# Quantising split between GpSimd and VectorE, and the order of three small steps in the group loop

## The edit

Of a piece's seven quantising steps VectorE does the first three; GpSimd does the last four, with a counter of its own (`level_step`), before it enters the group loop. The sums of squares come after the gate projection of slot 1, ahead of the output products, and go to bank `pT` instead of `pG`; the variance is taken ahead of `y_and_gate(1)`, and the root is taken ahead of that slot's `gacc` step. The scan for a pair of slots is done at the end of the odd slot before it (for pair 0: ahead of `y_and_gate(0)`), and its rows are loaded accordingly.

```diff
@@ sync @@
-                    sp.wait_ge(quant_step, 6 * (i - 2) + 2)
+                    sp.wait_ge(quant_step, 3 * (i - 2) + 2)
...
-                    if s % 2 == 0 and not (is_at(g, 0) and s == 0):
-                        if is_at(g, GROUPS) and s == 0:
+                    if s == 0 and not is_at(g, 0):
+                        if is_at(g, GROUPS):
                             sp.wait_ge(dat_out, 32)
-                        load_rows(s // 2)
+                        load_rows(0)
...
+                    if s % 2 and s < SLOTS - 1:
+                        load_rows((s + 1) // 2)
@@ gpsimd @@
+            for i in range(PIECES):
+                q, (d, z) = qq[:, i % 2, :], (dz[:, i % 2, w, :] for w in range(2))
+                pool.wait_ge(quant_step, 3 * (i + 1))
+                nc.gpsimd.tensor_tensor(q, q, z, ALU.add).then_inc(level_step, 1)
+                pool.wait_ge(level_step, 3 * i + 1)
+                nc.gpsimd.tensor_scalar(q, q, 0.0, float(LEVELS - 1), ALU.max, ALU.min).then_inc(level_step, 1)
+                pool.wait_ge(level_step, 3 * i + 2)
+                nc.gpsimd.tensor_tensor(q, q, z, ALU.subtract).then_inc(level_step, 1)
+                pool.wait_ge(level_step, 3 * i + 3)
+                nc.gpsimd.tensor_tensor(q, q, d, ALU.mult).then_inc(q_done, 1)
...
+                    if s == 1 and not is_at(g, 0):
+                        root(g)
                     pool.wait_ge(gsq_done, n)
...
-                    if s == 1 and not is_at(g, 0):
-                        root(g)
@@ tensor @@
                     def gate_projection():
...
-                        if s == 2:
-                            wait(pe, var_read, g)
                     def turn_x():
                         pe.wait_ge(xs_done, n)
+                        if s == 2:
+                            wait(pe, var_read, g)
...
                     def square_sums():
                         wait(pe, gacc_done, SLOTS * g)
-                        if own:
-                            pe.wait_ge(gate_done, n + 1)
+                        pe.wait_ge(xt_done, n if own else n - 1)
                         for j in range(HT):
-                            mm = pe.matmul(pG[:, j:j + 1], gacc[:, j * P:(j + 1) * P], ones[:, 0:1],
+                            mm = pe.matmul(pT[:, j:j + 1], gacc[:, j * P:(j + 1) * P], ones[:, 0:1],
...
                             gate_projection()
+                            if s == 1 and not first:
+                                square_sums()
...
-                        if s == 1 and not first:
+                        if s == 1 and not own:
                             square_sums()
@@ vector @@
             def quantise(i, step):
...
-                elif step == 2:
+                else:
                     ins = nc.vector.tensor_scalar(q, q, ROUND, ROUND, ALU.add, ALU.subtract)
-                elif step == 3:
-                    ins = nc.vector.tensor_tensor(q, q, z, ALU.add)
-                elif step == 4:
-                    ins = nc.vector.tensor_scalar(q, q, 0.0, float(LEVELS - 1), ALU.max, ALU.min)
-                elif step == 5:
-                    ins = nc.vector.tensor_tensor(q, q, z, ALU.subtract)
-                else:
-                    nc.vector.tensor_tensor(q, q, d, ALU.mult).then_inc(q_done, 1)
-                    return
...
                 j, step = i - 1 - (g < LATE), (g - LATE) % LG
-                if j >= 0 and step < LG - 1:
+                if j >= 0 and step < 3:
                     quantise(j, step)
-                elif j >= 1:
+                elif j >= 1 and step == LG - 1:
                     take_low(j - 1)
...
                         if not first:
+                            sum_falls(0)
                             y_and_gate(s, n)
...
-                    if s and s % 2 == 0:
-                        sum_falls(s // 2)
...
+                    if s == 1 and not first:
+                        take_variance()
                     if s > 0:
                         y_and_gate(s, n)
...
                         if not first:
-                            sum_falls(0)
                             scores(0)
-                    if s == 1 and not first:
-                        take_variance()
                     if not (first and s < 1):
                         g_low(s, n)
+                    if s % 2 and s < SLOTS - 1:
+                        sum_falls((s + 1) // 2)
```

More of the change, by code:

```diff
@@ L243, in build @@
             sem("abs_done"), sem("look_done"), sem("mask_done"), sem("over_done"), sem("act_mask"), sem("lookup_done"), sem("dz_done"), sem("quant_step"))
+        level_step = sem("level_step")
         dve_chain, act_chain = sem("dve_chain"), sem("act_chain")
@@ L1154, in quantise @@
             def quantise(i, step):
-                q, x, (d, z) = qq[:, i % 2, :], xq[:, i % 2, :], (dz[:, i % 2, w, :] for w in range(2))
+                q, x, d = qq[:, i % 2, :], xq[:, i % 2, :], dz[:, i % 2, 0, :]
                 if step:
-                    dve.wait_ge(quant_step, 6 * i + step)
+                    dve.wait_ge(quant_step, 3 * i + step)
                 if step == 0:
@@ L1301, in take_variance @@
                     dve.wait_ge(v_done, g)
-                    nc.vector.tensor_scalar(v4[:, :], pG[:, 0:HT], 1.0 / GS, EPS, ALU.mult, ALU.add).then_inc(var_read, 1)
+                    nc.vector.tensor_scalar(v4[:, :], pT[:, 0:HT], 1.0 / GS, EPS, ALU.mult, ALU.add).then_inc(var_read, 1)
                 def scale_and_add():
```

## What the kernel has to compute

```python
# quantise: threshold, step d and zero point zp are looked up for every element
x_quant = clip(round(x / d) + zp, 0, 31)
x_dequant = where(gi == G, 0, (x_quant - zp) * d)
# block
proj = x_dequant @ in_proj_w.T                   # gate, x, B, C, dt
xBC = silu(conv1d(xBC) + conv_b)                 # 4 taps along the tokens
cum = cumsum(dt * A)                             # within a sequence of 32
scores = (C B^T) * exp(cum_i - cum_j) * dt       # per head, lower triangle
y = scores @ x + D * x
g = y * silu(gate)
g = g * rsqrt(mean(g * g, over the group) + eps) # 8 groups of 1024 channels
x = x + (g * norm_w) @ out_w.T
```

## Where the time went without the edit

| what | value |
|---|---|
| median of 3 runs | 1861.62 us |
| the profiled execution, its own time | 1860.69 us |
| its span in the trace | 1858.8 us |
| TensorE busy | 1759.0 us (95%) |
| VectorE busy | 1382.0 us (74%) |
| ScalarE busy | 1096.2 us (59%) |
| GpSimd busy | 587.3 us (32%) |
| chain that ended last | PE 77%, DVE 11%, issue 5%, ACT 3%, POOL 2% |
| one 128x512 subtraction on GpSimd (L461), x256 | 1469 ns mean |
| granted TensorE clock, mean | 0.986 |

### One profiled run, no edit

How to read it: one execution, slowest core, us unless ns; L and a number is a source line. 1 busy time by engine, 2 the same in 40 slices (tenths; PEclk the granted TensorE clock), 3 DMA queues, 4 the chain that set the end, 5 groups by cost and what they waited for, 6 DMA issues and landing times.

```text
span 1858.8 us, 31486 instructions
## 1 busy us (share of the span) xinstructions
PE 1759.0 (95%) x11072; PEld 1380.7 (74%) x11072; DVE 1382.0 (74%) x1756; ACT 1096.2 (59%) x1611; POOL 587.3 (32%) x420
## 2 busy tenths in 40 slices
PE   6896789999999999999999999999999999889998
PEld 3445667777787777777777777777778787668887
DVE  6896587877777777777777777777877777648774
ACT  6864456666667666666576766666666667542111
POOL 0001233343334343434344434343343434300000
PEclk9997899999999999999999999999999999999999
DMA  7313233333324242433334334333332334321000
GB/s 177 84 24 121 79 97 103 91 102 91 102 91 110 85 134 81 122 91 101 103 93 147 114 85 129 89 105 102 91 102 91 102 91 116 98 86 42 11 11 17
DMA packets 100239, 172.45 MB, mean 93 GB/s; under 512 B 15152, under 2 KB 48176, under 8 KB 99936
## 3 DMA queue, kind: packets, MB, share of 16 engines
q1 hardware_dynamic: 99616, 169.73, 31.6%
q0 software_dynamic: 576, 2.10, 0.3%
HBM read 152.37 MB, written 2.62 MB: 83 GB/s over the span
## 4 chain that ended last, share of the span: by engine, by line
PE 77%; DVE 11%; issue 5%; ACT 3%; POOL 2%; DMA 1%; SPq 0%; DVEq 0%; POOLq 0%; ACTq 0%
PE ps_O L509 8%; PE ps_O L510 8%; PE ps_O L511 8%; PE ps_Y L620 7%; PE ps_X L509 7%; PE ps_X L511 6%; PE ps_X L510 6%; PE ps_G L511 6%; PE ps_G L509 6%; PE ps_G L510 5%; PE ps_T L605 2%; DVE acc L1309 2%; DVE gl L1112 2%; DVE fall L1331 1%; DVE mk L1151 1%
## 5 line engine op out<-in xcount | busy, mean ns | idle before, releaser
L461 POOL TENSOR_TENSOR wl_<-wraw,wh 128x512 fp32r<-128x512 f32 x256 | 370.7, 1469 | 406.4 <-ACT wh L839 406.4
L473 POOL TENSOR_TENSOR gacc<-gacc,gsq 128x512 f32<-128x512 f32 x112 | 172.6, 1541 | 538.2 <-ACT gsq L1019 538.2
L1266 DVE SCALAR_TENSOR_TENSOR xc<-ps_X,wo,xc 128x496 f32<-128x496 f32 (+2 forms) x384 | 275.4, 717 | 63.6 <-ACT xc L970 54.1
L509 PE MATMUL ps_X<-xh,wh 128*128 128x512 f32 x512 | 217.0, 424 | 12.6 <-DVE xc L1266 12.6
L509 PE MATMUL ps_O<-woh,gh 128*128 128x512 f32 x512 | 204.2, 399 | 25.9 <-DVE gl L1112 15.9
L1016 ACT ACTIVATE gh<-gg 128x512 fp32r<-128x512 f32 x128 | 80.6, 630 | 228.6 <-DVE gg L1286 228.6
L509 PE MATMUL ps_G<-xh,wh 128*128 128x512 f32 x512 | 210.6, 411 | 0.0
L511 PE MATMUL ps_X<-xh,wl_ 128*128 128x512 f32 x512 | 204.1, 399 | 0.0
L510 PE MATMUL ps_X<-xl,wh 128*128 128x512 f32 x512 | 203.4, 397 | 0.0
L510 PE MATMUL ps_O<-wol,gh 128*128 128x512 f32 x512 | 201.1, 393 | 0.0
L511 PE MATMUL ps_G<-xh,wl_ 128*128 128x512 f32 x512 | 200.8, 392 | 0.0
(11 more groups left out here) (303 smaller groups left out, 3633.3 us busy)
## 6 DMA issues: line engine op xcount, KB each, us to landing
wraw<-in_w_raw SPq DMA_DIRECT2D x130, 512.0 KB, 3.6
wo<-in_w_out SPq DMA_DIRECT2D x130, 259.5 KB, 3.7
da_rows<-row_store SPq DMA_DIRECT2D x256, 64.0 KB, 3.2
bd<-sco SPq DMA_DIRECT2D x256, 64.0 KB, 2.0
wbc<-in_w_bc SPq DMA_DIRECT2D x17, 517.0 KB, 6.0
xr<-in_x_cols SPq DMA_DIRECT2D x32, 256.0 KB, 6.2
stage<-in_w SPq DMA_DIRECT2D x4, 896.0 KB, 5.0
stage<-in_w2t SPq DMA_DIRECT2D x4, 896.0 KB, 5.3
```

Source lines behind the costliest of these rows:

```text
L461: nc.gpsimd.tensor_tensor(wl_[:, b1, cols], wraw[:, b1, cols], wh[:, b1, cols].bitcast(F32), ALU.subtract).then_inc(wl_done, 1)
L473: nc.gpsimd.tensor_tensor(gacc[:, :], gacc[:, :], src, ALU.add).then_inc(gacc_done, 1)
L509: pe.matmul(dst, sh, mh, start=(start and i == 0), stop=False)
L1266: ins = nc.vector.scalar_tensor_tensor(out=d[:, :, k:], in0=src[:, :, :L - k], scalar=w[:, CK - 1 - k:CK - k], in1=d[:, :, k:], op0=ALU.mu ...
```

## A guess before measuring

The prediction took TensorE to set the group loop's pace, idle only at group changes. From 1861.6 us it took 2.4 (loop) and 2 (first stage), added 3 (last piece): 1860 us, no change, between 1850 and 1869 us.

## Measured

The edit cost 1.8% of the run time.

The changed kernel takes 1895.45 us (median of 4 runs, 1890.99 to 1897.29) against 1861.66 us before (4 runs): a ratio of 1.0179, 95% interval 1.0159 to 1.0200. It is slower by 33.8 us, beyond my range of 1850 to 1869 us. The profiled execution took 1890.99 us with a span of 1889.3 us.

The account below looks back on a forecast made before the run.

Parts of the forecast that it names:

- The scan fits in slot 1: Group change, slot 1: the scan fills VectorE's 1.93 us wait for the root; scaling ends 0.16 us earlier, -2.4 us over 15 groups.
- A duration of 1.2 to 1.6 us for that scan: Slot 1 of a group change: time VectorE was expected to need for the scan just before it scales.
- it moves more than it shrinks: TensorE's stall at a group change: scaling ends about 0.4 us earlier after y, only 0.16 us earlier in all.
- The sums of squares ahead of the output and y products: Slot 1 of a group change: 0.92 us of TensorE work now stands first and pushes those products 0.24 us later.
- the way to a faster kernel: Group changes: both TensorE waits vanish, 19 us, if the scan fits without delaying scaling; 1845 us; faster by over 0.2%: chance 0.32.
- the other terms: Outside the group changes: -2 us over the first stage and +3 us for the last piece's quantising.
- The first wait: Slot 1 of group changes: TensorE's 15 waits for the gated value's low part, 9.3 us, should go.
- The first stage gains 2 us: First stage: VectorE loses four steps of 0.43 to 0.69 us a piece, estimated at -2 us over the stage.
- the last piece costs 3 us: End of quantising: four steps take some 5.5 us on GpSimd against 2.6 us on VectorE, holding up later work: +3 us.
- the way to a slower kernel: First stage: VectorE masks slowed beside GpSimd lose 1 us per piece; 1868 us; slower by over 0.2%: chance 0.27.

## Review

### Why the prediction was wrong

The prediction was 1860 us, no change; measured were 1895.45 us, 33.8 us slower. **The main cause is that the scan for the second pair of slots was put in slot 1, ahead of the scaling of the finished group's output products, where its rows had not yet landed.** With only the scans and their row transfers moved the kernel took 1885.92 us, 24.1 us more than before; with the quantising as before and all the loop changes, but those rows asked for a slot earlier, it took 1861.75 us, against 1885.62 us without that. The split of the quantising alone cost another 11.6 us.

Point by point:

- *The scan fits in slot 1 in the 1.93 us in which VectorE had waited for the root; -2.4 us in all.* This step failed. I costed the scan's duration and not the arrival of its input. SyncE works in order: the row requests stand behind the spreading of the scores, which waits for the scores of slot 0, and behind three weight transfers. They were issued at 757.80 us and landed at 765.15 us; VectorE had been idle for 1.74 us when the scan began. The request had stood at the same place before, but the scan then came 11.6 us after it. TensorE's waits for the scaling went from 9.9 to 34.4 us over the 15 group changes.
- *A duration of 1.2 to 1.6 us for that scan.* Also too small once the rows come early: it then runs beside a GpSimd step and took 2.08 us, and TensorE still waited 1.50 us at each change. That kernel took 1861.75 us, as the kernel before did: what I had written of the stall, that it moves more than it shrinks, holds there, and only there.
- *The stall itself was all I counted.* A longer stall also cost clock, at some of the changes: behind five of the 15 stalls the granted clock fell to 0.50. After one of 2.47 us the output products of slot 2 took 4.16 us in place of 2.91. The five groups with a drop took 91.0 us on average and the others 89.2 us, so the drops make about 9 us (an estimate) of the 19.0 us lost from the second group on. The waits make 15.2 us (24.5 us more for the scaling, 9.3 us less for the low part). The two sum to 5 us more than was lost. The kernel with the rows early shows as much: its two waits are 0.2 us longer in sum at each change than before, and its groups 0.1 us shorter. What saves that 0.3 us per change I have not traced.
- *The sums of squares ahead of the output and y products delay what follows by 0.24 us a group.* Right as arithmetic and wrong as a verdict: with the sums, variance and root moved and the scans left in place, the kernel took 1841.07 us, 21.0 us less than before. VectorE does wait for the y products there, but the root is ready when it gets to the scaling, and TensorE waits for neither. The gain of 19 us that I named as the way to a faster kernel (it makes 1843 us with the other terms, not the 1845 us that I wrote) was there, but it lay in the part that I counted as the cost, and moving the scan took it away.
- *The first wait, for the low part, goes because the scan leaves its path.* Right: 9.3 us at group changes before, none after. It went with the scans moved alone. It went as well with the squares moved alone, whose 0.92 us let the output products start later, and that way I had not seen.
- *The first stage gains 2 us, and the last piece costs 3 us.* The second is right in mechanism and a little small: four steps at the 1469 ns that I priced them with make 5.9 us and not 5.5, they took 6.4 us on GpSimd for 2.6 us on VectorE, and leaving them on VectorE gave back 3.8 us between the first B and the first x projection. The first has the wrong sign. I had read that a VectorE operation went from 0.69 to 1.63 us beside GpSimd, and had kept it as the way to a slower kernel, 1 us a piece. It was what happened: GpSimd was busy for about 9 us per piece beside VectorE's masks, whose mean went from 1267 to 1551 ns. Of the 19.9 us that VectorE gave up, masks and low parts took back 17.1 us. The split alone cost 11.6 us (1873.59 us), in its profiled execution 7.2 of them before the first B projection and 3.8 from the last piece. TensorE's longer waits for masks and stretches at the lower clock make up the 7.2 us by estimate; no run separates the two.

Split (+11.6 us) and loop changes (+23.6 us) make 35.2 us, next to the 33.8 us measured together. The scan of slot 1 with the wait for its rows turns a gain of 21 us in the loop into a loss of 24 us.

### What to carry to other kernels

When an operation that reads a transfer is moved ahead of something on the path, follow the transfer's request back through its issuing engine's order before counting on the slack; a slack is filled by when the input arrives, not by how long the operation takes. VectorE's masks and GpSimd's quantising steps side by side took 5.40 us for what alone is 3.6 and 3.4 us, and the scan beside a 1.04 us step of GpSimd took 0.85 us more, so count the time of an operation moved to GpSimd against whatever VectorE does beside it. And when a change bundles several moves, cost each by itself: the best of them may be hidden by the worst.

### What the runs showed of the hardware

- Fifteen stalls of 1.50 us, one per group change, left the granted clock at 1.00. Of fifteen stalls of 1.76 to 2.76 us five were followed, within 1.5 us of the restart, by over 3 us at 0.50; the shortest of the five was 2.25 us, and one of 2.62 us had no drop behind it. With a stall of 2.47 us, the output products behind it took 1.25 us longer than before.
- GpSimd's clip of 128x512 float32 with two constants took 1.92 us with VectorE idle, more than its subtraction of two tensors at 1.26 us; VectorE did the clip in 0.43 us and the subtraction in 0.69 us.
- Contention is mutual: beside VectorE's masks the same clip took 3.01 us and the subtraction 2.13 us, and three masks took 5.40 us in place of some 3.6.
